# A graph kernel's dense pass: the residual added by TensorE in PSUM and copied out by ScalarE

## The edit

ScalarE takes over the last step of a node tile, as a copy of the bank. The addition of `X1` is made by TensorE in the same bank: a product with the identity over 512 columns opens the accumulation, and the four transposes become products with the identity that add to it. ScalarE's new step is the first of a half. SyncE's list of transfers is reordered: the stores of `out` come one at a time, each followed by the load of the tile that takes the place of the `X1` just used, and the source rows are loaded two rounds ahead. GpSimd adds to the node tiles before the source rows. The last rounds of the pass are unrolled to fit the new lags.

```diff
@@ -299,13 +299,14 @@
             for n in range(NG - 2, NG + 2):
                 step(n, n % 4, n // 4 + 1)
 
-        def pairs(eng, step, lag):
+
+        def pairs(eng, step, lag, late=0):
             for n in range(8):
                 step(n, n % 4, n // 4 + 1)
-            with eng.Fori(2, NQ // 4) as q:
+            with eng.Fori(2, NQ // 4 - late) as q:
                 for j in range(4):
                     step(4 * q + j, j, q + 1)
-            for n in range(NQ - 1, NQ + lag):
+            for n in range(NQ - 1 - 4 * late, NQ + lag):
                 step(n, n % 4, n // 4 + 1)
 
 
@@ -484,35 +485,46 @@
                         return last, tiles[x][0:LASTP, :, :].rearrange("p r c -> p (r c)")
                     return slab(table, n), tiles[x][:, :, :].rearrange("p r c -> p (r c)")
 
+                def load_node(t, x):
+                    rows_dram, rows_here = rows_of(t, x, x_g, X1, x_last)
+                    sp.dma_start(rows_here, rows_dram).then_inc(s_nl[x], 16)
+
+                def load_src(n, j):
+                    need(sp, s_row, s_row_at(n - 2, "x1"))
+                    held(sp)
+                    sp.dma_start(XSL[j % 2][:, :, :].rearrange("p k c -> p (k c)"), slab(xs_g, NQ - 1 - n)).then_inc(s_xsl[j % 2], 16)
+
+
                 def step(n, j, rounds):
-                    if not outside(n, NQ):
-                        need(sp, s_row, s_row_at(n - 2, "x1"))
-                        held(sp)
-                        sp.dma_start(XSL[j % 2][:, :, :].rearrange("p k c -> p (k c)"), slab(xs_g, NQ - 1 - n)).then_inc(s_xsl[j % 2], 16)
-                        for half in range(2):
-                            t, x = tile_at(n, j, half, 0)
-                            need(sp, s_nfin, t - 7)
-                            rows_dram, rows_here = rows_of(t, x, x_g, X1, x_last)
-                            sp.dma_start(rows_here, rows_dram).then_inc(s_nl[x], 16)
-                    m, i, _ = back(n, j, rounds, 2)
-                    if not outside(m, NQ):
-                        sp.wait_ge(s_nrm, s_nrm_at(m, "hs"))
-                        for h in range(2):
-                            held(sp)
-                            sp.dma_start(slab(hss_g, NG - 2 - 2 * m + h).rearrange("p (k c) -> p k c", c=C), HS[i % 2][:, :, h, :]).then_inc(s_hw[i % 2], 16)
-                    m, i, _ = back(n, j, rounds, 4)
-                    if not outside(m, NQ):
-                        sp.wait_ge(s_mt, m + 1)
-                        for h in range(2):
-                            held(sp)
-                            sp.dma_start(slab(ag_g, NG - 2 - 2 * m + h), MTG[i % 2][:, h, :, :].rearrange("p k c -> p (k c)")).then_inc(s_aw[i % 2], 16)
-                        for half in range(2):
-                            t, x = tile_at(m, i, half, 0)
+                    for half in range(2):
+                        t, x = tile_at(n, j, half, 4)
+                        if not outside(t, ND):
                             sp.wait_ge(s_nfin, t + 1)
                             rows_dram, rows_here = rows_of(t, x % 4, out_g, OB, out_last)
                             sp.dma_start(rows_dram, rows_here).then_inc(s_nw[x % 4], 16)
-
-                pairs(sp, step, 4)
+                            t, x = tile_at(n, j, half, -4)
+                            if not outside(t, ND):
+                                load_node(t, x)
+                        if half and not outside(n + 2, NQ):
+                            load_src(n + 2, (j + 2) % 4)
+                        m, i, _ = back(n, j, rounds, 1)
+                        if not half and not outside(m, NQ):
+                            sp.wait_ge(s_nrm, s_nrm_at(m, "hs"))
+                            for h in range(2):
+                                held(sp)
+                                sp.dma_start(slab(hss_g, NG - 2 - 2 * m + h).rearrange("p (k c) -> p k c", c=C), HS[i % 2][:, :, h, :]).then_inc(s_hw[i % 2], 16)
+                        m, i, _ = back(n, j, rounds, 3)
+                        if half and not outside(m, NQ):
+                            sp.wait_ge(s_mt, m + 1)
+                            for h in range(2):
+                                held(sp)
+                                sp.dma_start(slab(ag_g, NG - 2 - 2 * m + h), MTG[i % 2][:, h, :, :].rearrange("p k c -> p (k c)")).then_inc(s_aw[i % 2], 16)
+
+                load_src(0, 0)
+                for t in range(8):
+                    load_node(t, t)
+                load_src(1, 1)
+                pairs(sp, step, 3, late=1)
                 for s in range(2):
                     sp.wait_ge(s_hw[s], 32 * last_round(s, 2, NQ))
                     sp.wait_ge(s_aw[s], 32 * last_round(s, 2, NQ))
@@ -607,12 +619,12 @@
                 for h in (1, 0):
                     for k in range(K):
                         gather(E2G[j][:, k, h, :], e2, eidx[:, NG - 2 - 2 * n + h, 1, k:k + 1], c_g[j])
-                pool.wait_ge(s_xsl[n % 2], 16 * (n // 2 + 1))
-                pool.tensor_tensor(XSL[n % 2][:, :, :], XSL[n % 2][:, :, :], bnrow[:, 1:2, :].to_broadcast([P, 2 * K, C]), ALU.add).then_inc(s_xs1, 1)
                 for half in range(2):
                     t, u = tile_at(n, j, half, 0)
                     pool.wait_ge(s_nl[u], 16 * (t // 8 + 1))
                     pool.tensor_tensor(X1[u][:, :, :], X1[u][:, :, :], bnrow[:, 1:2, :].to_broadcast([P, R, C]), ALU.add).then_inc(s_n1, 1)
+                pool.wait_ge(s_xsl[n % 2], 16 * (n // 2 + 1))
+                pool.tensor_tensor(XSL[n % 2][:, :, :], XSL[n % 2][:, :, :], bnrow[:, 1:2, :].to_broadcast([P, 2 * K, C]), ALU.add).then_inc(s_xs1, 1)
 
 
             for s in range(2):
@@ -756,6 +768,13 @@
                 need(act, s_oT, t - 1)
                 act.activation(OT[x % 2][:, :], pG[:, :], ACT.Relu, bias=cols[:, GB2:GB2 + 1]).then_inc(s_ot, 1)
 
+            def node_result(t, x):
+                s = x % 4
+                act.wait_ge(s_oT, t + 1)
+                if not (isinstance(t, int) and t < 4):
+                    act.wait_ge(s_nw[s], 4 * (t - s))
+                act.activation(OB[s][:, :, :], pR[:, :].rearrange("p (r c) -> p r c", c=C), ACT.Copy).then_inc(s_nfin, 1)
+
             def src_square(n, j):
                 act.wait_ge(s_row, s_row_at(n, "xc"))
                 need(act, s_nrm, s_nrm_at(n - 1, "ssq"))
@@ -789,6 +808,7 @@
                         if not outside(n - by, NQ):
                             part(*back(n, j, rounds, by)[0:2])
 
+                    node(node_result, 4)
                     node(node_root, 0)
                     if half:
                         src(src_root, 0)
@@ -804,7 +824,7 @@
                     node(node_square, -1)
 
             node_square(0, 0)
-            pairs(act, gcn1, 2)
+            pairs(act, gcn1, 3)
             ended(act)
             barrier(act, 4)
 
@@ -1270,13 +1290,6 @@
                 need(dve, s_nT, t)
                 dve.scalar_tensor_tensor(HN[:, :, :], xcn[s][:, :, :], 0.0, wide(lnn[s][:, 4, :]), ALU.max, ALU.mult).then_inc(s_nnrm, 1)
 
-            def node_result(t, x):
-                s = x % 4
-                dve.wait_ge(s_oT, t + 1)
-                if not (isinstance(t, int) and t < 4):
-                    dve.wait_ge(s_nw[s], 4 * (t - s))
-                dve.tensor_tensor(OB[s][:, :, :], pR[:, :].rearrange("p (r c) -> p r c", c=C), X1[x][:, :, :], ALU.add).then_inc(s_nfin, 1)
-
             def node_centre(t, x):
                 dve.wait_ge(s_n1, t + 1)
                 held(dve)
@@ -1300,7 +1313,6 @@
                     inside = not outside(n, NQ)
                     if not half and not outside(n + 1, NQ):
                         src_cells(n + 1, (j + 1) % 4)
-                    node(node_result, 4)
                     node(node_sumsq, 0)
                     if inside:
                         if half:
@@ -1577,8 +1589,9 @@
                 pe.wait_ge(s_ot, t + 1)
                 need(pe, s_nfin, t)
                 held(pe)
+                pe.matmul(pR[:, :], ident[:, :], X1[x][:, :, :].rearrange("p r c -> p (r c)"), start=True, stop=False)
                 for r in range(R // 2):
-                    last = pe.transpose(pR[:, r * P:(r + 1) * P], OT[x % 2][:, r * P:(r + 1) * P], ident[:, :])
+                    last = pe.matmul(pR[:, r * P:(r + 1) * P], OT[x % 2][:, r * P:(r + 1) * P], ident[:, :], start=False, stop=r == R // 2 - 1)
                 last.then_inc(s_oT, 1)
 
             def src_flags(n, j):
```

## The program it belongs to

```python
h = relu(layernorm(x));  x = x + two_edge_convs_with_batchnorm(h, edges)      # L0
h = relu(layernorm(x))
h = relu(gcn_conv(h, src, dst, deg_inv_sqrt, W1, b1))                         # 64 -> 128
x = x + relu(gcn_conv(h, src, dst, deg_inv_sqrt, W2, b2))                     # 128 -> 64
# gcn_conv: segment_sum((x @ W)[src] * norm) + b, with a self-loop for every node
```

## The kernel as it stood

| | us |
|---|---|
| median of three runs | 3495.53 |
| the profiled execution's own time | 3476.23 |
| its span in the trace | 3474.5 |
| busy: TensorE / VectorE / ScalarE / GpSimd | 2181.5 / 2716.3 / 1300.5 / 2565.6 |
| dense pass, first to last read of the result bank | 1656.6 to 2422.1 |
| TensorE's granted clock, mean of the execution | 0.701 of full speed |

### Its profile

One profiled execution on the slowest core, in us unless ns is written; L12 is line 12 of the kernel. 1 busy time (PEld: TensorE's weight loads), 2 busy tenths in 40 slices (PEclk: granted clock), 3 DMA queues, 4 the chain that ended last, 5 costly groups with the idle time before them and its releaser, 6 DMA issues.

```text
span 3474.5 us, 49486 instructions
## 1 busy us (share of the span) xinstructions
PE 2181.5 (63%) x9074; PEld 1024.3 (29%) x9074; DVE 2716.3 (78%) x6191; ACT 1300.5 (37%) x2406; POOL 2565.6 (74%) x2508
## 2 busy tenths in 40 slices
PE   5981113666555666564666666655777778787777
PEld 1220112222222333232222222222444344344443
DVE  6998778877776777776898989997877777777775
ACT  0003443433332333332455555554433333343333
POOL 4777777777775777776887777773677777777776
PEclk9995555766666666666788888888766665756665
DMA  1116883544443545553566666664422222222221
GB/s 41 26 25 199 293 280 102 143 125 126 124 124 88 78 78 78 80 75 84 112 131 133 129 133 131 127 135 112 78 60 61 59 62 59 60 60 59 56 56 20
DMA packets 359958, 347.58 MB, mean 100 GB/s; under 512 B 163898, under 2 KB 246125, under 8 KB 359880
## 3 DMA queue, kind: packets, MB, share of 16 engines
q1 hardware_dynamic: 284614, 272.64, 25.0%
q0 software_dynamic: 75264, 74.16, 19.8%
q10 hardware_dynamic: 2, 0.00, 0.0%
HBM read 194.66 MB, written 155.75 MB: 101 GB/s over the span
## 4 chain that ended last, share of the span: by engine, by line
POOL 27%; issue 19%; DVE 12%; PE 6%; ACT 2%; DMA 1%; DVEq 1%; ACTq 0%; POOLq 0%; SPq 0%
POOL GF L557 20%; POOL out L631 7%; PE bank L1566 2%; DVE HN L1271 2%; PE bank L1558 1%; DVE lns L1237 1%; DVE xcn L1283 1%; DVE X1S L1213 1%; DVE X1S L1216 1%; ACT sqn L737 1%; ACT HTN L752 1%; DMA GF<-ag,eidx 1%; DVE lns L1229 1%; DVE OB L1278 1%; DVE lnn L1268 1%
## 5 line engine op out<-in xcount | busy, mean ns | idle before, releaser
L557 POOL DMA_INDIRECT GF<-e,eidx x784 | 780.9, 996 | 271.6 <-issue 228.2
L557 POOL DMA_INDIRECT XD<-in_x,gidx x392 | 389.9, 995 | 158.9 <-issue 125.7
L631 POOL DMA_INDIRECT out<-XD,sidx x392 | 410.9, 1048 | 129.5 <-issue 116.0
L557 POOL DMA_INDIRECT GF<-ag,eidx x392 | 380.6, 971 | 165.2 <-issue 118.6
L557 POOL DMA_INDIRECT GF<-xx,gidx x392 | 405.0, 1033 | 119.5 <-issue 118.3
L1424 PE MATMUL bank<-ohc,ohp 128*128 128x392 bf16 x784 | 197.3, 339 | 27.4 <-DVE ohc L903 21.8
L1440 PE MATMUL bank<-ident,HP 128*128 128x128 f32 x196 | 54.7, 434 | 253.7 <-DVE HP L962 253.7
L1668 PE MATMUL bank<-ident,ZD 128*65 128x128 f32 x392 | 104.8, 419 | 145.0 <-DVE ZD L1383 144.8
L1678 PE MATMUL bank<-HTD,gw 128*64 128x512 f32 x196 | 189.8, 1071 | 0.0
L1676 PE MATMUL bank<-HT,gw 128*64 128x512 f32 x196 | 189.8, 1071 | 0.0
L1558 PE MATMUL bank<-ident,HN 128*128 128x128 f32 x392 | 77.9, 331 | 158.2 <-DVE HN L1271 157.6
(11 more groups left out here) (264 smaller groups left out, 6150.9 us busy)
## 6 DMA issues: line engine op xcount, KB each, us to landing
xx<-xxt SPq DMA_DIRECT2D x98, 272.0 KB, 4.5
e<-MT SPq DMA_DIRECT2D x196, 128.0 KB, 1.8
xt<-in_x SPq DMA_DIRECT2D x97, 256.0 KB, 4.7
X<-in_x SPq DMA_DIRECT2D x97, 256.0 KB, 4.8
out<-OB SPq DMA_DIRECT2D x97, 256.0 KB
hdp<-HDT SPq DMA_DIRECT2D x49, 256.0 KB, 3.0
xs<-GF SPq DMA_DIRECT2D x49, 256.0 KB, 3.1
m1p<-M SPq DMA_DIRECT2D x49, 256.0 KB
```

The costliest lines, as they stand in the source:

```text
L557: pool.indirect_dma_start(out=dest, out_offset=None, in_=table[:, :], in_offset=bass.IndirectOffsetOnAxis(ap=index, axis=0)).then_inc(land ...
L631: pool.indirect_dma_start(out=out[:, :], out_offset=bass.IndirectOffsetOnAxis(ap=sidx[:, NG - 1 - m, k:k + 1], axis=0), in_=XD[:, NG - 1 - ...
```

## On the chip

| | before | after |
|---|---|---|
| median of three runs, us | 3495.53 | 3526.99 |
| lowest to highest, us | 3487.48 to 3501.16 | 3526.53 to 3528.69 |
| profiled execution, us | 3476.23 | 3526.53 |
| span in the trace, us | 3474.5 | 3524.6 |
| first to last read of the result bank, us | 1656.6 to 2422.1 | 1655.8 to 2472.0 |

The ratio of after to before is 1.01, with a 95% interval of 1.0065 to 1.0134. The two spans differ by 50.1 us and the medians by 31.5, because the profiled execution of before was faster than all three timed ones. The dense pass holds the whole difference of the traces: from first to last read of the bank it takes 816.2 us where it took 765.5, 50.7 more, or 8.41 instead of 7.89 us a half.

A forecast was written before the change was run, and what follows sets the result against it. The prediction took a loop through ScalarE's square, the result bank and TensorE to hold VectorE: 1.7 us added against 1.36 idle, 0.34 us a half, 33 us over 98 halves, giving 3528 us, range 3445 to 3590.

The forecast's parts named there:

- VectorE's 0.69 us a half: Dense pass, 98 halves: VectorE loses its addition, which looks like 67 us gained; mostly replaced by waiting for ScalarE's square.
- That third: Share of VectorE's 0.69 us expected to be won, only in halves where the square is early: about 0.26 us a half.
- the 33 us: Predicted loss in the dense pass: HN's turning and the square behind it some 0.34 us later, times 98.
- The late bank: ScalarE's copy behind its square frees the result bank some 0.65 us after the square's end, 0.55 us later than before.
- TensorE's work and the delay of HN's turning: Before HN's turning: later bank and longer products, 1.7 us, against 1.36 us mean idle time; some 0.34 us delay a half.
- The 0.25 us for four plain products: Row turning on TensorE: four plain products instead of transposes take perhaps 0.25 us more a half.
- The opening product: TensorE's float32 product over 512 columns into the result bank: about 0.9 us, judged by a pair of products at 1.03.
- The clock: TensorE: more work may lower the granted clock, which costs more; no size given.
- GpSimd's waits: Earlier loads take away GpSimd's waits, which lie beside the path; no size given.

The follow-up runs named there:

- the last experiment: Against the kernel after: VectorE instead of ScalarE copies the sum out, where VectorE added before; x1 still added by TensorE. 3480.4 us, 0.9949 of the kernel before.

## Looking back

### Why the time came as predicted, and which steps failed

**The main cause.** The change made the kernel slower because ScalarE's copy, which frees the result bank, stands behind ScalarE's square, and TensorE's longer work into that bank has to wait for it before TensorE can turn HN, the normalized rows of the next node tile. Neither the late copy nor the longer work is slow alone. With x1 added by TensorE and the sum copied out by VectorE in the old place, the kernel took 3480.4 us, 0.9949 of the kernel before (each kernel is compared with runs of the kernel before beside it). With ScalarE's late copy but no product (x1 left out), it took 3472.0, or 0.9965; with both, 3527.0, or 1.01. And with all of the work kept and ScalarE's copy moved ahead of its second ReLU, into the half in which the sum is made, it took 3438.9 us, or 0.9842.

The halves of the dense pass (98, one node tile each) show how the two meet. Counted from the end of the square, the turning of HN starts after 3.42 us in the kernel before, 3.41 with the late copy alone, 3.97 with the longer work alone, and 4.48 with both. Before the change TensorE stood idle for HN, and that idle time takes up either of the two for the most part, but not both: its wait for HN went from 118.3 us to 5.8.

**That VectorE's 0.69 us a half would mostly not be won: right.** The prediction said that VectorE would wait for ScalarE's square instead. Its waits for the square rose from 36.5 us over 700 us to 132.4 over 750. With nothing added to TensorE's work (x1 left out) the relief, less the cost of the late copy, was worth 13 us of the 67 that 98 x 0.69 makes, a fifth; the prediction had put it at a third, or 0.26 us a half. That third never entered the prediction's sum: with it, 25 of the 33 us would have gone. The prediction gave no reason for leaving it out. The trace has one: TensorE came last to HN in the new kernel, so an HN that is ready earlier wins nothing there.

**The late bank: right, and a little small.** The prediction had the bank free 0.55 us later, counted from the square. The traces have TensorE's work into the bank starting 0.59 us after the square's end instead of 0.11 us before it, 0.70 later.

**TensorE's work and the delay of HN's turning: mis-sized.** The prediction added about 1.15 us of work, set the sum of 1.7 us against 1.36 us of mean idle time before HN's turning, and got 0.34 us of delay. Measured from the square, the turning came 1.06 us later (4.48 against 3.42). The delay of 1.06 and the used-up slack of 1.36 make 2.42 us; less the bank's 0.70, that leaves about 1.7 us of added work. Both terms of the added work failed. The 0.25 us for four plain products in place of four transposes had no row behind it; in the mean the plain products took 1.46 us a tile (128.7 us over 88) where the transposes took 0.77 (67.0 over 87), 0.69 more. The opening product took 1.28 us (112.6 over 88) where 0.9 was assumed. The two make 1.97 us; neighbouring groups overlap in part, so the delay grew by less. Part of the size is the clock: the plain products took 1.05 us in one half and 1.92 in the next, at granted clocks of 1.00 and 0.50 in these stretches, and the transposes of the kernel before 0.63 and 1.09, at 1.00 and 0.50.

**The clock: wrong in sign.** The prediction said that more TensorE work may lower the granted clock. It rose, from 0.84 to 0.90 of 2.4 GHz in the dense pass. TensorE no longer stands idle before HN's turning, and the turning and the first layer's products, which the half waits for, ran more often at the higher of the clock's two levels (2.4 against 1.2 GHz): from HN's turning to the end of the next square took 4.02 us instead of 4.58. The mean instruction of the first layer's products fell from 795 to 641 ns and of HN's turning from 328 to 288 ns; over a tile that is 0.29 and 0.13 us, 0.42 of the 0.56. With ScalarE's copy early, taking the product away and transposing the rows again lowered the clock from 0.91 to 0.81, brought that stretch from 4.31 to 4.91 us and the kernel from 3438.9 to 3490.9 us (0.9842 and 0.9992 of the kernel before). The Trainium skill, TensorE: Matmul & The Clock Gate, section HAM oscillation — how this bites in real kernels, describes TensorE falling back to half rate in the gaps between pieces of its work, so that each next piece starts slow. The trace of the kernel with the early copy and no product agrees: after 4.32 us without work the turning took 1.11 us and the first layer's products 2.08, where a half of the kernel after has 0.66 and 1.13.

**The sum.** A half is 1.06 us longer up to HN's turning and 0.56 us shorter behind it: 0.50, times 98 is 49 us, and the dense pass of the traces is 50.7 us longer. That is more than the 31.5 us between the medians, as the traced execution of the kernel before was 19 us faster than its median. That the predicted 33 us came so near to 31.5 is luck: two errors of opposite sign partly cancelled, a delay three times as large and a credit from the clock that wasn't in the sum. The forecast that the change is slower, by about 1%, because TensorE's longer work waits for a later bank and uses up the slack before HN, was right; the size of that work and the sign of the clock were not.

**GpSimd's waits: wrong, without effect.** The prediction said that earlier loads would take waits away from GpSimd, and that these lie beside the path. GpSimd's waits for loaded node tiles rose from 27.5 us over 700 us to 119.9 over 750. They do lie beside the path: with the new order of transfers alone the kernel took 3484.1 us beside 3484.8, and the kernel with the early copy, which has the same order, was the fastest of all.

**What stays open.** The credit from the clock wasn't isolated from everything else in the stretch behind HN's turning. Over eight kernels that stretch shortens as the clock rises, from 4.93 us at 0.74 to 4.04 at 0.92, apart from small steps and the kernel with the early copy (4.31 at 0.91); but a filler that does TensorE work and nothing else wasn't tried. Each run without the product also has transposes in place of plain products, so it isn't shown which of the two kept the clock up. Nor is it known how much of the gain of the early copy is VectorE's relief, as no run has the early bank, the product and VectorE's copy together. Why the node loads came later for GpSimd wasn't tried either.

### What to carry to other kernels

When a copy frees a buffer that another engine waits for, its place in the copying engine's list can count more than its duration (here the same copy of 0.6 us, in two places, gave 3527.0 and 3438.9 us): put it where that engine waits anyway, in the half in which the data is ready, and not behind work of the loop that bounds the kernel. Take the size of new TensorE work from rows at both levels of the clock: the same four products took 1.05 and 1.92 us. And where TensorE waits for the loop to come round, added TensorE work can pay for itself through the granted clock: look at the clock, and at the duration of the products on the path, before counting such work as a cost.

### What the runs showed that I had not expected

- Less TensorE work went with a slower kernel: 3438.9 us with x1's product and plain products, 3490.9 with neither (both with the early copy). The granted clock in the dense pass was 0.91 and 0.81.
- Executions of the kernel before spread with their clock. Of the eleven timed beside the last experiment, the three slowest (3508.0 to 3514.6 us) had granted clocks of 0.666 to 0.669, and the two fastest (3476.4 and 3487.3) 0.691 and 0.685, though the one at the highest clock, 0.697, took 3490.7. The kernel with TensorE's part alone, at 0.712 to 0.719, stayed within 3476.6 to 3487.1, and the kernel after within 2.2 us in its three runs. That more TensorE work makes a kernel steadier isn't shown: the one with the early copy spread over 18 us in four runs.
- Four float32 products with the identity over 128 columns took 1.05 us where four transposes of the same size took 0.63, both at a granted clock of 1.00.
